# The x projection of a GRU: one float32 matmul, or three float32r matmuls of split operands

**Trace summary.** The page is one execution under the profiler, slowest core; times in us unless marked ns, Lnnn a source line. Parts: engine busy times, 40 slices in busy tenths (PEclk is TensorE's granted clock), DMA queues, the critical chain, the costliest instruction groups (busy, mean ns, idle before and its releaser), DMA issues.

```text
span 1789.5 us, 91717 instructions
## 1 busy us (share of the span) xinstructions
PE 1670.9 (93%) x36268; PEld 1408.2 (79%) x36268; DVE 1064.7 (59%) x7566; ACT 785.2 (44%) x4289; POOL 240.3 (13%) x647
## 2 busy tenths in 40 slices
PE   7899989898989898989898989898989899799998
PEld 7778878787878787878787878787878787576775
DVE  6677656566666666656566656666666666122222
ACT  2244444444444444444444444444444444334433
POOL 2211111111101011111111111111111111111111
PEclk6555555555555555555555555555555555899999
DMA  4200000000000000000000000000000001010100
GB/s 142 64 7 13 13 14 13 14 13 14 13 14 13 14 13 14 13 14 13 14 13 14 13 13 14 8 13 11 16 11 13 14 13 37 25 48 0 48 24 24
DMA packets 33590, 36.36 MB, mean 20 GB/s; under 512 B 3250, under 2 KB 30646, under 8 KB 33079
## 3 DMA queue, kind: packets, MB, share of 16 engines
q1 hardware_dynamic: 33078, 29.53, 5.3%
HBM read 21.13 MB, written 8.39 MB: 16 GB/s over the span
## 4 chain that ended last, share of the span: by engine, by line
PE 76%; issue 10%; DVE 4%; POOLq 4%; ACT 3%; POOL 3%; DMA 0%; SPq 0%; DVEq 0%; ACTq 0%
PE bank L424 72%; ACT u_t L872 2%; PE bank L802 1%; POOLq L398 1%; DVE zc L1192 1%; POOL st L402 1%; PE bank L493 1%; PE bank L461 1%; DVE f_mx L1123 1%; POOLq L400 1%; ACT tz L903 1%; POOL st L389 1%; DVE h_hi L1196 1%; POOLq L403 1%; PE bank L469 0%
## 5 line engine op out<-in xcount | busy, mean ns | idle before, releaser
L424 PEld LDWEIGHTS bank<-h_hi,wpart 128*128 128x128 bf16 x10668 | 355.8, 105 | 150.8 <-DVE h_hi L1196 138.0
L424 PE MATMUL bank<-h_hi,wpart 128*128 128x8 f16 x10668 | 421.4, 169 | 17.1 <-DVE h_hi L1196 13.4
L424 PE MATMUL bank<-h_lo,wpart 128*128 128x8 f16 x7112 | 317.9, 168 | 0.4 <-DVE h_lo L1201 0.4
L1169 DVE SCALAR_TENSOR_TENSOR rh_hi<-tr,h_half 128x8 f16<-128x8 f32 x1024 | 167.2, 167 | 253.6 <-ACT tr L901 245.6
L424 PE MATMUL bank<-x_blk,wx 128*128 128x128 f32 x792 | 278.5, 458 | 7.8 <-DMA wx<-in_Wh 7.8
L424 PEld LDWEIGHTS bank<-h_lo,wpart 128*128 128x128 bf16 x7112 | 258.3, 104 | 0.5 <-DVE h_lo L1201 0.5
L424 PE MATMUL bank<-rh_hi,wpart 128*128 128x8 f16 x6096 | 248.9, 170 | 2.4 <-DVE rh_hi L1169 2.0
L901 ACT ACTIVATE tr<-bank 128x8 f32<-128x8 f32 x1024 | 146.6, 178 | 157.2 <-PE bank L424 152.7
L424 PEld LDWEIGHTS bank<-x_blk,wx 128*128 128x128 f32 x792 | 202.7, 318 | 14.3 <-DMA wx<-in_Wh 7.8
L424 PEld LDWEIGHTS bank<-rh_hi,wpart 128*128 128x128 bf16 x6096 | 207.5, 105 | 4.2 <-DVE rh_hi L1169 3.2
L1192 DVE SCALAR_TENSOR_TENSOR zc<-tz,cand 128x8 f32<-128x8 f32 x1024 | 126.6, 165 | 132.7 <-ACT cand L910 121.8
(11 more groups left out here) (150 smaller groups left out, 2297.2 us busy)
## 6 DMA issues: line engine op xcount, KB each, us to landing
x_blk<-in_xT SPq DMA_DIRECT2D x33, 128.0 KB, 2.2
xt<-in_xrows SPq DMA_DIRECT2D x32, 128.0 KB, 2.0
mixed<-xo SPq DMA_DIRECT2D x32, 128.0 KB, 1.8
out<-result SPq DMA_DIRECT2D x8, 512.0 KB, 2.9
x<-mixed SPq DMA_DIRECT2D x12, 256.0 KB, 4.4
hm<-in_qT SPq DMA_DIRECT2D x6, 256.0 KB
hm<-in_scT SPq DMA_DIRECT2D x12, 128.0 KB
x<-in_w1T SPq DMA_DIRECT2D x1, 1024.0 KB, 7.4
```

The source lines that it names most:

```text
L424: return pe.matmul(o, l, r, start=start, stop=True, skip_group_check=True)
L1169: dve.scalar_tensor_tensor(rh_hi[:, m, :], tr[:, m, :], 1.0, h_half[:, m, :], ALU.add, ALU.mult).then_inc(rhh_ok, 1)
```

**Old kernel.**

| what | value |
|---|---|
| time, median of 3 | 1790.64 us (1790.49 to 1792.66) |
| profiled execution, span | 1789.5 us |
| PE (TensorE matmul) busy | 1670.9 us, 93% |
| PEld (TensorE weight load) busy | 1408.2 us, 79% |
| DVE (VectorE) busy | 1064.7 us, 59% |
| ACT (ScalarE) busy | 785.2 us, 44% |
| POOL (GpSimd) busy | 240.3 us, 13% |
| float32 x matmuls, PE records | 792, 278.5 us, mean 458 ns |
| their weight loads | 792, 202.7 us, mean 318 ns |
| chain that ended last | PE 76%, issue 10%, DVE 4%, POOLq 4%, ACT 3%, POOL 3% |
| granted TensorE clock, 800 to 1400 us | 0.50 |

**Computes.**

```python
def step(h, inp):
    x_t, prop = inp
    comb = jnp.concatenate([x_t, h], axis=-1)
    z = jax.nn.sigmoid(comb @ Wz + bz)
    r = jax.nn.sigmoid(comb @ Wr + br)
    comb2 = jnp.concatenate([x_t, r * h], axis=-1)
    h_cand = jnp.tanh(comb2 @ Wh + bh)
    h_new = (1.0 - z) * h + z * h_cand
    h_next = jnp.where(prop, jnp.tanh(h_new @ Wp + bp), h_new)   # prop: every 4th step
    return (h_next, h_new)
...
x = x + _L0_ffn_ref(_L0_cond_ref(x, ...), ...)
x = x + _L1_ffn_ref(_L1_cond_ref(x, ...), ...)
```

**Modification.** Each x block and the x weights are split into a high part, rounded to float32r, and the rest, kept in float32r too. The matmul of one float32 pair becomes three float32r matmuls: high by high, low weight by high x, high weight by low x. GpSimd splits each x block with two operations on 128x256 elements; after the first blocks, the split of block n + 3 stands behind the FFN statistics of block n in its order. VectorE splits the weights once, with two operations on 128x1536 elements that stand at the head of its work. A buffer of x is free for the next load as soon as it is split.

```diff
+        x_hi = sb("x_hi", [P, 2, K2, TOK], FP32R)
+        x_lo = sb("x_lo", [P, 2, K2, TOK], FP32R)
+        wx_hi = sb("wx_hi", [P, K2, 3, D], FP32R)
+        wx_lo = sb("wx_lo", [P, K2, 3, D], FP32R)
...
-                    sp.wait_ge(x_used, 2 * j + 3 + par)
+                    sp.wait_ge(x_split, 2 * j + 3 + par)
                     load_block(2 * j + 4 + par, par)
...
+            def split_x(n, par, loads, used):
+
+                pool.wait_ge(x_in[par], 16 * loads)
+                if used is not None:
+                    pool.wait_ge(x_used, used)
+                pool.tensor_tensor(x_hi[:, par, :, :], x_blk[:, par, :, :],
+                                   ones32[:, :].unsqueeze(1).broadcast_to([P, K2, TOK]), ALU.mult).then_inc(x_coarse, 1)
+                pool.wait_ge(x_coarse, n + 1)
+                pool.tensor_tensor(x_lo[:, par, :, :], x_blk[:, par, :, :], x_hi[:, par, :, :].bitcast(FP32),
+                                   ALU.subtract).then_inc(x_split, 1)
+
+            split_x(0, 0, 1, None)
+            split_x(1, 1, 1, None)
...
-            with pool.Fori(0, NBLK) as n:
+            split_x(2, 0, 2, 1)
+            with pool.Fori(0, NPAIR - 1) as j:
+                for par in range(2):
+                    n = 2 * j + par
+                    stats(n, 0, D)
+                    stats(n, 1, H)
+                    split_x(n + 3, 1 - par, j + 2 + par, n + 2)
+            for n in range(NBLK - 2, NBLK):
                 stats(n, 0, D)
                 stats(n, 1, H)
...
-                l = mm(o, wx32[:, k, gt, m * P:(m + 1) * P], x_blk[:, b, k, :], start=start)
+                mm(o, wx_hi[:, k, gt, m * P:(m + 1) * P], x_hi[:, b, k, :], start=start)
+                mm(o, wx_lo[:, k, gt, m * P:(m + 1) * P], x_hi[:, b, k, :])
+                l = mm(o, wx_hi[:, k, gt, m * P:(m + 1) * P], x_lo[:, b, k, :])
...
-                        pe.wait_ge(x_in[1 - b], 16 * (j + 1 + b))
+                        pe.wait_ge(x_split, 2 * j + b + 2)
...
-            pe.wait_ge(ld["wx"], 16 * 3)
-            pe.wait_ge(x_in[0], 16)
+            pe.wait_ge(wx_split, 1)
+            pe.wait_ge(x_split, 1)
...
+            dve.wait_ge(ld["wx"], 16 * 3)
+            dve.tensor_copy(wx_hi[:, :, :, :], wx32[:, :, :, :]).then_inc(wx_coarse, 1)
+            dve.wait_ge(wx_coarse, 1)
+            dve.tensor_tensor(wx_lo[:, :, :, :], wx32[:, :, :, :], wx_hi[:, :, :, :].bitcast(FP32),
+                              ALU.subtract).then_inc(wx_split, 1)
             dve.wait_ge(ld["b"], 64)
```

More of the change, by code:

```diff
@@ L24 @@
 FP16 = mybir.dt.float16
+FP32R = mybir.dt.float32r
 INT32 = mybir.dt.int32
@@ L209, in build_program @@
         x_used = sem("x_used")
+        x_coarse, x_split = sem("x_coarse"), sem("x_split")
+        wx_coarse, wx_split = sem("wx_coarse"), sem("wx_split")
         fs = {n: sem("f_" + n) for n in
@@ L279, in _ @@
             for par in range(2):
-                sp.wait_ge(x_used, 1 + par)
+                sp.wait_ge(x_split, 1 + par)
                 load_block(2 + par, par)
@@ L290, in _ @@
                     rows(j, par)
-                    sp.wait_ge(x_used, 2 * j + 3 + par)
+                    sp.wait_ge(x_split, 2 * j + 3 + par)
                     load_block(2 * j + 4 + par, par)
             rows(NPAIR - 2, 0)
-            sp.wait_ge(x_used, NBLK - 1)
+            sp.wait_ge(x_split, NBLK - 1)
             load_block(0, 0)
```

**Effect.** Slower: a run takes 2.4% more time than it did.

With the change the kernel takes 1833.43 us (median of 4 runs, 1832.11 to 1834.14) against 1791.3 us: ratio 1.0235, 95% interval 1.022 to 1.0249. It is 42 us slower.

A forecast was written before the change was run, and what follows sets the result against it. The prediction took a step to be bound by the latency of TensorE, ScalarE, VectorE and back. It summed 1790.6 + 3 (start) + 9 (splits) to about 1802 us, named 1801, range 1786 to 1832.

The forecast's parts named there:

- the delay by GpSimd's splits: Loop: GpSimd's two operations per block, about 0.65 us each, delay the state update 0.3 us in 31 blocks, 9 us (0 to 20).
- a float32 matmul just fits its hole: Loop step: the 0.77 us x matmul fills TensorE's wait for the new state; making it shorter saves nothing.
- a float32r matmul costs a quarter of a float32 one: x matmuls: price taken for float32r, which no row shows; three then take 0.58 us.
- three fit the hole: Loop step: three float32r matmuls, 0.58 us, fit into TensorE's wait for the new state; expected saving none.
- The far case that it named: Loop: float32r at half price, 1.16 us a fill, 0.39 us over in 384 places, 150 us more, about 1940 us.
- The 3 us put on the start: Kernel start: VectorE waits for and splits the x weights before its bias work; the bias comes about 3 us later.

**Why the prediction was right and wrong.**

The prediction forecast a slower kernel, 1801 us within 1786 to 1832, and 1833.4 us was measured. The direction held and the size did not: it saw 12 us of 42. Four things in it failed: the delay by GpSimd's splits was put too low, the x matmuls were taken to cost nothing in the loop, their part in the later start had no term, and neither had the loop's back edges.

**The largest part of the loss, GpSimd's splits holding VectorE's state update, was named and undersized.** It was put at 0.3 us in each of 31 blocks, 9 us. It is 0.54 us in step 12 (counted from 0) of 30 blocks, 3.70 to 4.24 us, 15.9 us in all. That step goes back to 3.71 us when the two GpSimd operations are narrowed to 8 columns, which made the kernel 12 us faster (1833.4 to 1821.7 us), and it stays at 4.24 us when only the float32 matmul is put back (1809.2 us). The place could be read from the kernel before: the FFN statistics end at 631.29 us, and VectorE's first operations on the new state (`h_hi`) last from 632.13 to 632.37 us. Two operations of 0.65 us back to back from there, as the prediction priced them, would end at 632.59 us, 0.22 us behind `h_hi`. The measured ones took 0.73 and 0.72 us, the second started 0.81 us behind the first, and `h_hi` ended 0.10 us behind the second. These additions are small one by one, and together they are more than half of the delay of 0.50 us that they make at `h_hi`. So the forecast's 0.3 us was close to what the kernel before could show, and too low all the same.

The Trainium skill, GPSIMD Engine Reference, section Key points, says that GpSimd shares its SBUF interfaces with VectorE, with contention when a VectorE instruction has two SBUF inputs. The trace agrees: `h_hi` reads `zc` and `keep` from SBUF and took 0.75 us for two operations instead of 0.24 while GpSimd's 128x256 subtraction ran.

**That a float32 matmul just fits its hole, the time in which TensorE waits for the new state, and that shortening it gives nothing, was right.** With two float32r matmuls in the hole, or with one float32, the steps that have only x matmuls took 2.43 or 2.44 us, as they did with three.

**That a float32r matmul costs a quarter of a float32 one, and that three fit the hole, failed.** The quarter was taken without a row to show it. A float32r matmul leaves one record and a float32 one two, and at the lower of TensorE's two rates each record takes 0.21 us from start to start: 36 took 7.75 us at the start of the kernel, and in a step they start at 656.21, 656.47 and 656.68 us. So float32r costs half, three of them cost 0.64 us where one float32 costs 0.43, and the projection became longer. Nine of the twelve fills (the x matmuls of one step) in a block have room for that. Those beside two transposes do not: 2.45 to 2.57 us and 2.43 to 2.53 us, 6.6 us in all, and 1.4 us more at the third such place, ahead of step 0. With two float32r matmuls per fill both steps went back to 2.43 and 2.45 us. The prediction looked at a step without other work in the hole and took it for all of them. The far case that it named, half the float32 price, had the right price and a wrong consequence: it counted 0.77 us for a float32 matmul from its record, and an end that is modelled is not the time until the next one can start.

The Trainium skill, FP8 and Floating Point Precision, section TensorE Precision Notes, has true float32 take four passes through the array. A quarter follows from that only if float32r takes one pass in a quarter of the time. The traces have 0.21 us for a float32r matmul against 0.43 us for a float32 one, and this measured half decides here.

**The 3 us put on the start were right for the splitting of the weights, 2.6 us, and missed 4 us.** With the float32 matmul back and the splits kept, the first state update was 2.6 us late; with float32r it was 6.6 us late. Part of the 4 us is the 12 records more (with two matmuls per fill it was 5.0). The rest, 2.4 us, goes with TensorE's rate: with float32 fills the next 16 float32 records took 1.93 us, with float32r fills, even at the same number of records, 3.56 us.

**The back edges of the loop, 9.1 us, were not seen at all.** TensorE stalls twice at each of 14 back edges, and no other engine releases it in the profile. The second stall came after 53 matmuls and took 1.5 us before, and after 18 and 2.5 us with the change, because 36 more matmuls lie ahead of the loop. In both kernels a 16 KB packet of the DMA queue for instructions starts 0.6 us after the first stall, and TensorE goes on 2.5 us after the packet's start (medians); with 53 matmuls in hand it works for 1.58 us of that time, with 18 for 0.64 us. The old kernel with 36 small matmuls ahead of its loop, and nothing else, took 1.0066 times as long (1799.3 against 1787.4 us) and stalled after 18 as well; the changed kernel without the 36 stalled after 53 and fell from a ratio of 1.0235 to 1.0165, of which 2.5 us come from its shorter start. How far the back edges of one run differ from another's with the same layout is not settled: with the splits narrowed they cost 12.8 us instead of 9.1, and TensorE's instructions were the same.

**The sum.** 15.9 (splits) + 9.1 (back edges) + 6.6 (two steps per block) + 6.6 (start) + 2.1 (all else) = 40.3 us at the last state update, and the timed difference is 42 us.

**What to carry to other kernels.**

Before giving GpSimd wide work in a loop that is bound by latency, lay its start and end over VectorE's two-input operations in the timeline: here a small one that began inside a wide GpSimd operation ended just behind it, so the delay is read from where each of the two starts and ends, gaps included, and not from an average. Filling a hole costs nothing only where it is measured in every step that uses it, the fullest ones first. And a change that adds instructions ahead of a hot loop can change the stalls at its back edge; compare these "issue" waits, how many matmuls come before the second one, and when the packets of the instruction queue start, ahead of explaining a few tenths of a per cent otherwise.

**What the runs showed of the hardware.**

- Small float32r matmuls cost half of float32 ones, 0.21 us each at the lower rate for 128x128 by 128 columns, and their weight loads show 0.29 to 0.33 us, against 0.10 us for the bf16 ones.
- Each of the two stalls of TensorE at a back edge of the loop goes with one 16 KB packet of the DMA queue of kind "instruction". The second ends 2.3 to 2.5 us (medians of the seven kernels) after that packet starts, whether TensorE has 18 or 53 matmuls in hand meanwhile.
- The row of the granted clock can mislead. Windows of the kernel before and of the kernel after (length, busy time of PE, PEld, DVE, ACT and POOL, granted clock, DMA share, GB/s):

```profile
18.00:20.00 2.00, 1.02 (x5) 1.02 (x5) 1.92 (x8) 1.04 (x2) 1.85 (x2) 0.50 1.11 318
```

```profile
20.00:24.00 4.00, 4.00 (x20) 4.00 (x21) 1.92 (x9) 1.62 (x6) 1.45 (x2) 1.00 0.54 156
```

The kernel after shows 1.00 (2.4 GHz) from the start on. Yet its 16 float32 records on `h_ring` at 25.61 us took 3.58 us. In the old kernel with 36 matmuls more ahead of its loop the same 16 records took 3.58 us at a granted 0.50 (1.2 GHz), at 18.44 us, and in the kernel before, at 13.80 us, 16 such records took 1.94 us, at a row of 1.00 as well. So the row's 1.00 does not tell the rate: the durations of the kernel after are those of 0.50. Kernels with float32 fills at the start show 0.50 in the loop and those with float32r show 1.00, and their steps take the same 2.43 us.

The Trainium skill, TensorE: Matmul & The Clock Gate, section What's actually happening, says that the throttled state is the default and that activity releases it. The durations agree in the kernel before: its 24 x records started 0.21 us apart from 7.78 to 12.85 us, at a row of 1.00, and the 16 float32 records behind them, at 13.80 us, took 1.94 us. With float32r fills no release is seen at the start: 36 records without a pause, 7.75 us of them, left the next 16 float32 records at 3.56 us. Why float32r matmuls did not raise the rate is not shown.
